# Attention on one core: the product with the values as one piece of 512 columns instead of two pieces of 256

## The chip, the cores and the metric

The kernel runs on one core of a Trainium2 chip. The metric is the time of one execution in microseconds (us) on the device. Before the change it is 794.53 us, the median of 3 runs (794.26 to 796.26).

## What is computed

Two transformer layers over 8 sequences of 512 tokens with 128 features. The change touches only the attention of the first layer (16 heads of 8 features), here cut to its core:

```python
Q = lora_linear(x, Wq, ...).reshape(N, S, HEADS, HEAD_DIM)   # N=8, S=512, 16 heads of 8
K = lora_linear(x, Wk, ...)...
V = lora_linear(x, Wv, ...)...
energy = einsum('nqhd,nkhd->nhqk', Q, K) / sqrt(HEAD_DIM)
attn = softmax(energy, axis=-1)
out = einsum('nhqk,nkhd->nqhd', attn, V)
```

Beside it the first layer has a mixture of 8 experts, and the second layer a linear attention and a quantised feed-forward part. Both come after the attention in time.

## The kernel before

The attention runs from about 67 us to 432 us of the span. It is a loop over 8 **batches** (one sequence each, `n`). A batch is 4 **groups** of 4 heads (`r`), a group is 4 blocks of 128 keys (`t`), and one block of one group is a **unit** (`u = 4 r + t`, so a batch has units 0 to 15). The order of the work on each engine is written out by hand; semaphores join the engines, and each engine takes its instructions strictly in the order of the program.

In a unit TensorE (PE) issues four **pairs**, `i` = 0 to 3, one per head:

- `maximum` (L922): scores of 128 queries against 512 keys, for the row maximum, worked two groups (8 units) ahead. It waits until VectorE (DVE) has reduced the bank of three such products earlier (`mx_read`). DVE's **reduction** (L1056) takes the maximum over the 512 columns, and DVE does four of them per unit.
- `scores` (L940): scores of 128 keys against 512 queries, with the maximum folded in. It waits until ScalarE (ACT) has read the bank of three such products earlier (`exp_done`). ACT's **exponential** (L1030) writes `PR`.

Each kind has three banks of PSUM in turn (`TURNS`). The two products of a pair use different rows of the array and run side by side.

The product with the values (`results`, L953) of the unit before goes behind the third and the fourth pair: half 0 (256 of 512 queries, four heads in four column strips) behind pair 2, half 1 behind pair 3. Half 0 waits for the four exponentials of that unit, and where the unit before was the first of a group (so in units 1, 5, 9 and 13) also until ACT has copied the finished group out of its bank (`copy_group`, L1018, behind the exponentials of units 0, 4, 8 and 12).

Some units carry more on PE. Four **transpositions** with float32 input stand one behind each pair in units 2, 7, 10 and 14 (`turn_group`, L815) and 3 (`turn_batch`, L823); unit 4 has four projections, two behind pair 2 and two behind pair 3 (`project`, L831). In units 0, 6, 8 and 12 a small transposition of the maxima (`turn_maxima`, L932) stands between pair 2 and the product with the values. It waits for GpSimd (POOL), which splits the maxima into two bfloat16 parts (L861, L863) once DVE has reduced the last block of a group. DVE does further, behind a unit's four reductions, `copy_maxima` (L1063) in units 0, 6, 8 and 12 and `scale_group` (L848, L850) in units 2, 7, 10 and 14. `turn_group` of unit 7 waits for the `copy_maxima` of unit 6, `turn_batch` of unit 3 for the `scale_group` of unit 2, and the projections for ACT's `copy_batch` (L838), behind the exponentials of unit 3.

Of the kernel before, what the change touches and what calls it, by code (L numbers as in the profile page):

```python
# [16 lines left out]
NB, S, D = 8, 512, 128  # L17
TOK = NB * S
TPB = S // P
NT = NB * TPB  # L20
H, HD = 16, 8
QUAD, GRP = 4, 4
# [82 lines left out]
def wait(eng, s, count):  # L105

    if not (isinstance(count, int) and count <= 0):
        eng.wait_ge(s, count)
# [652 lines left out]
def attention_phase(nc, ctx, A, g, blocks):  # L761
# [3 lines left out]
    PS, X, K2, Q2, VB, PR, WT, ident, identb, SLOT, XS, XNORM, stacked = (g[k] for k in (  # L765
        'PS', 'X', 'K2', 'Q2', 'VB', 'PR', 'WT', 'ident', 'identb', 'SLOT', 'XSORT', 'XNORM', 'stacked'))
# [9 lines left out]
    UNITS = GRP * TPB  # L776
    AHEAD = 2 * TPB
    SCB, OB, MB = 3, 6, 7
# [10 lines left out]
    s_made, exp_done, pv_done, o_copied, o_turned, inverted, o_scaled = (sem("c_" + n) for n in (  # L789
        's_made', 'exp_done', 'pv_done', 'o_copied', 'o_turned', 'inverted', 'o_scaled'))  # L790
    f_turned, f_copied, y_made, y_copied, y_added = (sem("c_" + n) for n in ('f_turned', 'f_copied', 'y_made', 'y_copied', 'y_added'))

    def batches(eng, body):

        for n in range(NB):
            body(n, n % 2, n // 2, n == 0, n == NB - 1)

    def ahead(n, par, u):

        return (n, par, u + AHEAD) if u + AHEAD < UNITS else (n + 1, 1 - par, u + AHEAD - UNITS)  # L800
# [53 lines left out]
    with nc.Block() as block:  # L854
        @block.gpsimd
        def _(pool):
            def split_maxima(k):
                n, r = k // GRP, k % GRP
                pool.wait_ge(mx_read, QUAD * (UNITS * n + TPB * (r + 1)))
                wait(pool, m_turned, k - 1)  # L860
                nc.gpsimd.tensor_copy(MHL[:, r % 2, 0, :, :], MX[:, r % 2, :, :]).then_inc(mx_high, 1)  # L861
                pool.wait_ge(mx_high, k + 1)
                nc.gpsimd.tensor_tensor(MHL[:, r % 2, 1, :, :], MX[:, r % 2, :, :], MHL[:, r % 2, 0, :, :],  # L863
                                        ALU.subtract).then_inc(mx_split, 1)

            def scatter(t):
                pool.indirect_dma_start(out=XS[:, :], out_offset=bass.IndirectOffsetOnAxis(ap=SLOT[:, t:t + 1], axis=0),  # L867
                                        in_=XNORM[:, t, :], in_offset=None,
                                        bounds_check=SLOTS - 1, oob_is_err=True).then_inc(scattered, 16)

            AT_ONCE = 6
            split_maxima(0)
            split_maxima(1)
            place_tokens(nc, pool, g)
            pool.wait_ge(g['cleared'], 16)
            for k in range(2, GRP * NB):
                for t in range(min(NT, AT_ONCE * (k - 2)), min(NT, AT_ONCE * (k - 1))):
                    scatter(t)
                split_maxima(k)
                if k % GRP == 2 and k > GRP:  # L880
                    add_output(pool, k // GRP - 1)
            pool.wait_ge(scattered, 16 * NT)
# [31 lines left out]
        @block.tensor  # L914
        def _(pe):
            def maximum(n, par, u, j):

                r, t = u // TPB, u % TPB
                k = QUAD * (UNITS * n + u) + j
                wait(pe, mx_read, k - TURNS + 1)  # L920
                strip = slice(STRIP * (j // PAIR), STRIP * (j // PAIR) + PARTS)
                nc.tensor.matmul(PS[:, k % TURNS, :], Q2[strip, par, r, j % PAIR, t * P:(t + 1) * P], K2[strip, par, r, :],  # L922
                                 start=True, stop=True).then_inc(mx_made, 1)

            def turn_maxima(n, r):

                pe.wait_ge(mx_split, GRP * n + r + 1)

                wait(pe, o_scaled, GRP * n + r - 2)
                if r == 2:  # L930
                    wait(pe, y_copied, n)
                nc.tensor.transpose(PS[0:2 * QUAD * TPB, MB, 0:P // 2].bitcast(BF16), MHL[:, r % 2, :, :, :].rearrange(  # L932
                    "p c j t -> p (c j t)"), identb[:, :]).then_inc(m_turned, 1)

            def scores(n, par, u, i):
                r, t = u // TPB, u % TPB
                k = QUAD * (UNITS * n + u) + i
                wait(pe, exp_done, k - TURNS + 1)
                strip = slice(STRIP * (HEAD[i] // PAIR), STRIP * (HEAD[i] // PAIR + 1))
                nc.tensor.matmul(PS[:, SCB + k % TURNS, :], K2[strip, par, r, t * P:(t + 1) * P],  # L940
                                 Q2[strip, par, r, HEAD[i] % PAIR, :], start=True, stop=True).then_inc(s_made, 1)

            def results(n, par, u, half):

                r, t = u // TPB, u % TPB
                if half == 0:
                    pe.wait_ge(exp_done, QUAD * (UNITS * n + u + 1))
                    if t == 0:
                        wait(pe, o_copied, GRP * n + r)
                q = slice(half * S // 2, (half + 1) * S // 2)  # L950
                for j in range(QUAD):
                    k = t * VW + 9 * (QUAD * r + j)
                    mm = nc.tensor.matmul(PS[32 * j:32 * j + 32, OB, q], VB[:, par, k:k + 32], PR[:, u % 2, j, q],  # L953
                                          start=(t == 0 and half == 0), stop=(t == TPB - 1 and half == 1))
                if half == 1:
                    mm.then_inc(pv_done, 1)

            def earlier_results(n, par, u, first, half):

                if u > 0:  # L960
                    results(n, par, u - 1, half)
                elif not first:
                    results(n - 1, 1 - par, UNITS - 1, half)

            def body(n, par, q, first, last):
                for u in range(UNITS):
                    r, t = u // TPB, u % TPB
                    more = not (last and u + AHEAD >= UNITS)
                    mx = ahead(n, par, u)
                    if t == 0:  # L970
                        pe.wait_ge(m_placed, 16 * M_DMAS * (GRP * n + r + 1))
                    if u + AHEAD == UNITS and more:
                        pe.wait_ge(stacked[1 - par], 16 * STACK_DMAS * (q + 1 + par))
                    for i in range(QUAD):
                        if more:
                            maximum(*mx, i)
                        scores(n, par, u, i)
                        if u == GROUP_TURNED[r] and r > 0:
                            turn_group(pe, n, r - 1, i, maxima=not (last and r == GRP - 1))
                        if u == GROUP_TURNED[0] and not first:  # L980
                            turn_group(pe, n - 1, GRP - 1, i)
                        if u == 3 and not first:
                            turn_batch(pe, n - 1, i)
                        if u == 4 and i >= 2 and not first:
                            project(pe, n - 1, 2 * i - 4)
                            project(pe, n - 1, 2 * i - 3)
                        if u == MAXIMA_TURNED[r] and i == 2 and not (last and r == GRP - 1):
                            turn_maxima(n if r < GRP - 1 else n + 1, (r + 1) % GRP)
                        if i >= 2:
                            earlier_results(n, par, u, first, i - 2)  # L990

            def count_experts():

                pe.wait_ge(routes.oh_made, 1)
                nc.tensor.matmul(PS[:, OB, 0:(NT + 1) * E], routes.before[:, :], routes.ohb[:, :], start=True, stop=False)
                for d in range(1, NT + 1):
                    mm = nc.tensor.matmul(PS[:, OB, d * E:(NT + 1) * E], routes.allone[:, :], routes.ohb[:, 0:(NT + 1 - d) * E],
                                          start=False, stop=(d == NT))
                mm.then_inc(routes.counted, 1)

            pe.wait_ge(stacked[0], 16 * STACK_DMAS)
            for u in range(AHEAD):
                for j in range(QUAD):
                    maximum(0, 0, u, j)
                if u == TPB:
                    turn_maxima(0, 0)
                if u == 2:
                    count_experts()
            pe.wait_ge(routes.counts_copied, 1)
            batches(pe, body)  # L1010
            results(NB - 1, 1, UNITS - 1, 0)
            results(NB - 1, 1, UNITS - 1, 1)

        @block.scalar
        def _(act):
# [725 lines left out]
```

## Time and profile before

| | |
|---|---|
| median of 3 runs | 794.53 us (794.26 to 796.26) |
| profiled execution, its own time | 795.55 us |
| its span | 793.8 us |
| PE busy | 700.1 us (88%) |
| DVE busy | 623.0 us (78%) |
| ACT busy | 485.5 us (61%) |
| period of one batch of the attention | 45.63 us |
| granted clock of PE in it | 1.00 |

The profile is one execution. Busy time of PE is modelled from pipelined matmuls, whose records overlap; how fast PE really goes is read from the distances between the starts of instructions. A float32 matmul leaves two records, so the four matmuls of a half are eight records of L953. In a timeline a row is a run of like instructions: its start, its length and its count.

### The profile page before, as it was taken

The page shows a single profiled execution, that of the slowest core. Times are in us where ns is not written, and L with a number is a line of the kernel's source. Part 1 is how long each engine was busy: PE and PEld are TensorE (multiplying, and loading weights), DVE is VectorE, ACT ScalarE, POOL GpSimd, SP SyncE. Part 2 cuts the span into 40 slices and gives each one's busy share as a digit, 9 for nine tenths or more (in the row PEclk, how much of TensorE's full clock was granted, in tenths as well). Part 3 has the DMA queues.
Part 4 walks back from the last instruction along what each step waited for, and adds up shares of the span by engine and source line. Part 5 has one row for each costly group of instructions (what it writes and reads, how often), then busy time and mean ns, then how long its engine had stood idle before and what let it go on. Part 6 is the DMA issues. An engine that isn't in the chain of part 4 may idle for free. (4 is left out here: it accounts for less than half of the span.)

```text
span 793.8 us, 15036 instructions
## 1 busy us (share of the span) xinstructions
PE 700.1 (88%) x5473; PEld 394.4 (50%) x5473; DVE 623.0 (78%) x1268; ACT 485.5 (61%) x974; POOL 179.9 (23%) x263
## 2 busy tenths in 40 slices
PE   5979999999999999999999999926788798797895
PEld 3622223233333333333334999924676576585684
DVE  7779998989999898989951566434789878879874
ACT  4704787888788888878887444413354454454551
POOL 5704752000000100001010000045533523524100
PEclk9966999999999999999999999966698898989996
DMA  4661221111110101111010122100000000001000
GB/s 150 193 198 50 95 72 64 32 56 33 56 33 19 52 19 57 33 56 32 2 46 7 54 62 63 55 24 13 13 5 24 14 18 24 13 14 28 1 14 26
DMA packets 39544, 36.18 MB, mean 46 GB/s; under 512 B 5672, under 2 KB 35112, under 8 KB 39472
## 3 DMA queue, kind: packets, MB, share of 16 engines
q1 hardware_dynamic: 30816, 22.43, 9.4%
q10 hardware_dynamic: 6608, 8.61, 3.8%
q0 software_dynamic: 2048, 4.20, 1.7%
q8 instruction: 44, 0.72, 0.4%
q14 instruction: 28, 0.23, 0.1%
HBM read 19.09 MB, written 13.50 MB: 41 GB/s over the span
## 5 line engine op out<-in xcount | busy, mean ns | idle before, releaser
L1056 DVE TENSOR_REDUCE c_MX<-PS 128x1 f32<-128x512 f32 x512 | 318.4, 681 | 28.9 <-PE PS L922 26.8
L1030 ACT ACTIVATE PR<-PS 128x512 f32<-128x512 f32 x512 | 279.9, 608 | 72.9 <-PE PS L940 70.3
L922 PE MATMUL PS<-K,ARENA 48*128 48x512 bf16 x512 | 181.5, 399 | 10.8 <-DVE c_MX L1056 4.5
L940 PE MATMUL PS<-ARENA,K 64*128 64x512 bf16 x512 | 175.6, 388 | 0.0
L953 PE MATMUL PS<-PR,VB 128*32 128x256 f32 x2048 | 164.7, 392 | 1.8 <-ACT PR L1030 0.5
L922 PEld LDWEIGHTS PS<-K,ARENA 48*128 48x128 bf16 x512 | 43.1, 94 | 148.0 <-DVE c_MX L1056 109.2
L953 PEld LDWEIGHTS PS<-PR,VB 128*32 128x32 f32 x2048 | 41.6, 108 | 51.1 <-issue 38.6
L861 POOL CAST c_MHL<-c_MX 128x16 bf16<-128x16 f32 x32 | 6.3, 198 | 267.5 <-DVE c_MX L1056 267.4
L617 PE MATMUL PS<-b_XBT,ARENA 128*128 128x128 f32 x468 | 59.0, 276 | 0.0
L1230 POOL DMA_INDIRECT WALL<-results_sorted,d_slots x32 | 36.7, 1148 | 90.3 <-DVE d_slots L1530 81.9
L617 PEld LDWEIGHTS PS<-b_XBT,ARENA 128*128 128x128 f32 x468 | 55.4, 192 | 0.1
L940 PEld LDWEIGHTS PS<-ARENA,K 64*128 64x128 bf16 x512 | 42.9, 93 | 15.6 <-ACT PR L1030 9.7
L696 DVE TENSOR_TENSOR b_HT<-PS,b_SG 128x384 f32<-128x384 f32 x39 | 21.7, 558 | 36.1 <-PE PS L617 31.9
L815 PE MATMUL PS<-ident,c_OS 128*128 128x128 f32 x128 | 41.1, 325 | 1.4 <-DVE c_MT L1063 0.4
L1449 ACT COPY WALL<-PS 128x256 f32<-128x256 f32 x32 | 11.9, 372 | 45.7 <-PE PS L1332 45.7
L1332 PE MATMUL PS<-ident,ARENA 128*128 128x128 f32 (+1 forms) x96 | 18.8, 311 | 20.4 <-DVE ARENA L176 20.4
L867 POOL DMA_INDIRECT tokens_sorted<-XNORM,SLOT x32 | 31.8, 992 | 10.9 <-issue 9.6
L629 PE MATMUL PS<-WALL,b_HT 128*128 (+1 forms) x234 | 32.6, 275 | 0.1
L815 PEld LDWEIGHTS PS<-ident,c_OS 128*128 128x128 f32 x128 | 17.6, 138 | 29.8 <-issue 29.8
L1347 PE MATMUL PS<-WF,WALL 128*128 128x128 f32 (+1 forms) x192 | 30.6, 301 | 0.6 <-ACT WALL L1450 0.6
L670 ACT COPY b_YB<-PS 128x128 f32<-128x128 f32 x39 | 10.4, 267 | 33.0 <-PE PS L629 33.0
L629 PEld LDWEIGHTS PS<-WALL,b_HT 128*128 128x128 f32 (+1 forms) x234 | 29.2, 192 | 0.3 <-issue 0.3
(226 smaller groups left out, 1123.7 us busy)
## 6 DMA issues: line engine op xcount, KB each, us to landing
WALL<-in_experts ACTq DMA_DIRECT2D x8, 576.0 KB, 3.8
qk_parts<-TURNS SPq DMA_DIRECT2D x8, 512.0 KB, 3.2
ARENA<-qk_parts SPq DMA_DIRECT2D x96, 32.0 KB
K<-qk_parts SPq DMA_DIRECT2D x48, 64.0 KB
tokens_sorted<-zeros ACTq DMA_DIRECT2D x1, 2496.0 KB, 11.5
b_XB<-tokens_sorted SPq DMA_DIRECT2D x39, 64.0 KB, 1.9
results_sorted<-b_YB SPq DMA_DIRECT2D x39, 64.0 KB, 1.5
VB<-V SPq DMA_DIRECT2D x8, 288.0 KB
```

Source lines behind the costliest of these rows:

```text
L617: mm = nc.tensor.matmul(PS[:, bank + b % 2, c * P:(c + 1) * P], WGU[:, b % 2, k + c * P:k + (c + 1) * P], XBT[:, b % 2, :], start=True, st ...
L629: mm = nc.tensor.matmul(PS[:, YBK + b % 2, 0:D], HT[0:w, b % 2, c * P:(c + 1) * P], WALL[0:w, ds(experts[b], 1), k:k + P].rearrange("p a h ...
L696: nc.vector.tensor_tensor(HT[:, b % 2, :], PS[:, UB + b % 2, 0:IP], SG[:, b % 2, :], ALU.mult).then_inc(h_made, 1)
L815: tr = nc.tensor.transpose(PS[:, MB, t * P:(t + 1) * P], OS[:, t * P:(t + 1) * P], ident[:, :])
L867: pool.indirect_dma_start(out=XS[:, :], out_offset=bass.IndirectOffsetOnAxis(ap=SLOT[:, t:t + 1], axis=0), in_=XNORM[:, t, :], in_offset=None,
L922: nc.tensor.matmul(PS[:, k % TURNS, :], Q2[strip, par, r, j % PAIR, t * P:(t + 1) * P], K2[strip, par, r, :], start=True, stop=True).then_ ...
L940: nc.tensor.matmul(PS[:, SCB + k % TURNS, :], K2[strip, par, r, t * P:(t + 1) * P], Q2[strip, par, r, HEAD[i] % PAIR, :], start=True, stop ...
L953: mm = nc.tensor.matmul(PS[32 * j:32 * j + 32, OB, q], VB[:, par, k:k + 32], PR[:, u % 2, j, q], start=(t == 0 and half == 0), stop=(t == ...
L1030: nc.scalar.activation(PR[:, u % 2, HEAD[j], :], PS[:, SCB + k % TURNS, :], ACT.Exp, scale=float(HD) ** -0.5).then_inc(exp_done, 1)
L1056: nc.vector.tensor_reduce(MX[:, r % 2, j, t:t + 1], PS[:, k % TURNS, :], AX.X, ALU.max, negate=True).then_inc(mx_read, 1)
L1230: pool.indirect_dma_start(out=YG[:, t, :], out_offset=None, in_=YS[:, :], in_offset=bass.IndirectOffsetOnAxis(ap=slots[:, t:t + 1], axis=0 ...
L1347: mm = nc.tensor.matmul(y, HT[0:w, t % 2, c * P:(c + 1) * P], WF[0:w, (2 * IC + c) * P:(2 * IC + c + 1) * P], start=False, stop=(c == IC - 1))
```

## The change

`results` no longer takes a half: it issues its four matmuls over all 512 columns at once, and stands behind pair 2 only. The wait for the exponentials, the wait for the copied group and the signal `pv_done` stay; the signal now comes with the one piece, ahead of pair 3.

```diff
-            def results(n, par, u, half):
+            def results(n, par, u):
                 r, t = u // TPB, u % TPB
-                if half == 0:
-                    pe.wait_ge(exp_done, QUAD * (UNITS * n + u + 1))
-                    if t == 0:
-                        wait(pe, o_copied, GRP * n + r)
-                q = slice(half * S // 2, (half + 1) * S // 2)
+                pe.wait_ge(exp_done, QUAD * (UNITS * n + u + 1))
+                if t == 0:
+                    wait(pe, o_copied, GRP * n + r)
                 for j in range(QUAD):
                     k = t * VW + 9 * (QUAD * r + j)
-                    mm = nc.tensor.matmul(PS[32 * j:32 * j + 32, OB, q], VB[:, par, k:k + 32], PR[:, u % 2, j, q],
-                                          start=(t == 0 and half == 0), stop=(t == TPB - 1 and half == 1))
-                if half == 1:
-                    mm.then_inc(pv_done, 1)
+                    mm = nc.tensor.matmul(PS[32 * j:32 * j + 32, OB, :], VB[:, par, k:k + 32], PR[:, u % 2, j, :],
+                                          start=(t == 0), stop=(t == TPB - 1))
+                mm.then_inc(pv_done, 1)
...
-                        if i >= 2:
-                            earlier_results(n, par, u, first, i - 2)
+                        if i == 2:
+                            earlier_results(n, par, u, first)
...
-            results(NB - 1, 1, UNITS - 1, 0)
-            results(NB - 1, 1, UNITS - 1, 1)
+            results(NB - 1, 1, UNITS - 1)
```

What stands on PE at the two places of which the prediction speaks (L951 is L953 of before). First unit 6 of the first batch, from its pair 2 on, then the first pair of unit 7 with its transposition. Before:

```order
L922 MATMUL PS<-K,ARENA 128x512 [waits c_mx_read]
L940 MATMUL PS<-ARENA,K 128x512 [waits c_exp_done]
L932 MATMUL PS<-identb,c_MHL 32x128 [waits c_mx_split]
L953 MATMUL PS<-PR,VB 32x256 [waits c_exp_done]
L953 MATMUL PS<-PR,VB 32x256 x3
L922 MATMUL PS<-K,ARENA 128x512 [waits c_mx_read]
L940 MATMUL PS<-ARENA,K 128x512 [waits c_exp_done]
L953 MATMUL PS<-PR,VB 32x256 x4
L922 MATMUL PS<-K,ARENA 128x512 [waits c_mx_read]
L940 MATMUL PS<-ARENA,K 128x512 [waits c_exp_done]
L815 MATMUL PS<-ident,c_OS 128x128 [waits c_m_copied,c_o_copied]
```

Now, at the same place:

```order
L922 MATMUL PS<-K,ARENA 128x512 [waits c_mx_read]
L940 MATMUL PS<-ARENA,K 128x512 [waits c_exp_done]
L932 MATMUL PS<-identb,c_MHL 32x128 [waits c_mx_split]
L951 MATMUL PS<-PR,VB 32x512 [waits c_exp_done]
L951 MATMUL PS<-PR,VB 32x512 x3
L922 MATMUL PS<-K,ARENA 128x512 [waits c_mx_read]
L940 MATMUL PS<-ARENA,K 128x512 [waits c_exp_done]
L922 MATMUL PS<-K,ARENA 128x512 [waits c_mx_read]
L940 MATMUL PS<-ARENA,K 128x512 [waits c_exp_done]
```

Pair 3 stands behind the whole piece instead of behind half of it, and unit 7's first pair follows pair 3 at once. The second place is unit 5 of the same batch, from its pair 2 on, where the product also waits for the copied group. Before:

```order
L922 MATMUL PS<-K,ARENA 128x512 [waits c_mx_read]
L940 MATMUL PS<-ARENA,K 128x512 [waits c_exp_done]
L953 MATMUL PS<-PR,VB 32x256 [waits c_o_copied,c_exp_done]
L953 MATMUL PS<-PR,VB 32x256 x3
L922 MATMUL PS<-K,ARENA 128x512 [waits c_mx_read]
L940 MATMUL PS<-ARENA,K 128x512 [waits c_exp_done]
L953 MATMUL PS<-PR,VB 32x256 x4
```

Now:

```order
L922 MATMUL PS<-K,ARENA 128x512 [waits c_mx_read]
L940 MATMUL PS<-ARENA,K 128x512 [waits c_exp_done]
L951 MATMUL PS<-PR,VB 32x512 [waits c_o_copied,c_exp_done]
L951 MATMUL PS<-PR,VB 32x512 x3
L922 MATMUL PS<-K,ARENA 128x512 [waits c_mx_read]
L940 MATMUL PS<-ARENA,K 128x512 [waits c_exp_done]
```

The waits are on the same instructions as before; what has moved is the second half, from behind pair 3 to ahead of it.

## Rows read from the trace of the kernel before

**Rows 1.** The page: busy time of the engines, and the reductions' group.

```profile
PE 700.1 (88%) x5473; PEld 394.4 (50%) x5473; DVE 623.0 (78%) x1268; ACT 485.5 (61%) x974; POOL 179.9 (23%) x263
...
L1056 DVE TENSOR_REDUCE c_MX<-PS 128x1 f32<-128x512 f32 x512 | 318.4, 681 | 28.9 <-PE PS L922 26.8
```

**Rows 2.** Busy time by stretch, one batch: length, then each engine; PEclk.

```profile
294.43:340.06 45.63, 44.51 (x420) 14.75 (x417) 42.01 (x77) 37.57 (x71) 2.93 (x9) 1.00 0.13 39
```

**Rows 3.** Timeline of PE around the end of unit 8.

```profile
320.18 0.39 PE L922 MATMUL PS<-K,ARENA 48*128 48x512 bf16 x1
...
320.50 0.64 PE L953 MATMUL PS<-PR,VB 128*32 128x256 f32 x8
321.07 0.39 PE L922 MATMUL PS<-K,ARENA 48*128 48x512 bf16 x1
...
321.30 0.38 PE L922 MATMUL PS<-K,ARENA 48*128 48x512 bf16 x1
```

**Rows 4.** Timeline of PE in unit 13.

```profile
331.72 0.40 PE L953 MATMUL PS<-PR,VB 128*32 128x256 f32 x4
...
332.92 0.64 PE L953 MATMUL PS<-PR,VB 128*32 128x256 f32 x8
```

**Rows 5.** Chain of waits, second layer: two records of a 352-column float32 matmul.

```profile
584.54 0.59 PE PS L1319 x2
```

**Rows 6.** Timeline of all engines in unit 12.

```profile
328.68 3.67 DVE L1056 TENSOR_REDUCE c_MX<-PS 128x1 f32<-128x512 f32 x6
...
330.01 0.39 PE L922 MATMUL PS<-K,ARENA 48*128 48x512 bf16 x1
...
330.57 0.23 PE L932 MATMUL PS<-identb,c_MHL 128*32 128x128 bf16 x1 [0.17 <-POOL c_MHL L863]
...
331.16 0.39 PE L922 MATMUL PS<-K,ARENA 48*128 48x512 bf16 x1
...
331.48 0.64 PE L953 MATMUL PS<-PR,VB 128*32 128x256 f32 x8
331.62 0.60 ACT L1030 ACTIVATE PR<-PS 128x512 f32<-128x512 f32 x1 [0.32 <-PE PS L940]
```

**Rows 7.** Timeline of ACT behind unit 12's exponentials.

```profile
332.19 0.59 ACT L1018 COPY c_OS<-PS 128x512 f32<-128x512 f32 x1
```

**Rows 8.** Timeline of DVE in unit 1: its last three reductions.

```profile
298.25 1.88 DVE L1056 TENSOR_REDUCE c_MX<-PS 128x1 f32<-128x512 f32 x3
```

**Rows 9.** Timeline from unit 2's last reduction into unit 3.

```profile
302.28 0.69 DVE L1056 TENSOR_REDUCE c_MX<-PS 128x1 f32<-128x512 f32 x1 [0.36 <-PE PS L922]
...
303.00 0.39 PE L922 MATMUL PS<-K,ARENA 48*128 48x512 bf16 x1
...
303.43 0.69 DVE L1056 TENSOR_REDUCE c_MX<-PS 128x1 f32<-128x512 f32 x1
...
303.51 0.33 PE L823 MATMUL PS<-ident,c_OT 128*128 128x128 f32 x1
303.77 0.39 PE L922 MATMUL PS<-K,ARENA 48*128 48x512 bf16 x1
```

**Rows 10.** Timeline from unit 3's last reduction into unit 4.

```profile
305.93 0.69 DVE L1056 TENSOR_REDUCE c_MX<-PS 128x1 f32<-128x512 f32 x1 [0.44 <-PE PS L922]
...
306.45 0.58 ACT L838 COPY c_OF<-PS 128x512 f32<-128x512 f32 x1
...
307.41 0.71 PE L831 MATMUL PS<-SW,c_OF 128*128 128x128 f32 x4
308.05 0.64 PE L953 MATMUL PS<-PR,VB 128*32 128x256 f32 x8
```

**Rows 11.** Timeline from unit 6's last two reductions into unit 7.

```profile
314.18 1.28 DVE L1056 TENSOR_REDUCE c_MX<-PS 128x1 f32<-128x512 f32 x2
...
315.61 0.69 DVE L1056 TENSOR_REDUCE c_MX<-PS 128x1 f32<-128x512 f32 x1
...
315.72 0.30 PE L815 MATMUL PS<-ident,c_OS 128*128 128x128 f32 x1
```

**Rows 12.** Timeline of DVE: the last reduction of unit 7.

```profile
318.11 0.69 DVE L1056 TENSOR_REDUCE c_MX<-PS 128x1 f32<-128x512 f32 x1 [0.44 <-PE PS L922]
```

More of the change, by code:

```diff
@@ L941, in scores, with earlier_results @@
                                  Q2[strip, par, r, HEAD[i] % PAIR, :], start=True, stop=True).then_inc(s_made, 1)
-            def results(n, par, u, half):
+            def results(n, par, u):
                 r, t = u // TPB, u % TPB
-                if half == 0:
-                    pe.wait_ge(exp_done, QUAD * (UNITS * n + u + 1))
-                    if t == 0:
-                        wait(pe, o_copied, GRP * n + r)
-                q = slice(half * S // 2, (half + 1) * S // 2)
+                pe.wait_ge(exp_done, QUAD * (UNITS * n + u + 1))
+                if t == 0:
+                    wait(pe, o_copied, GRP * n + r)
                 for j in range(QUAD):
                     k = t * VW + 9 * (QUAD * r + j)
-                    mm = nc.tensor.matmul(PS[32 * j:32 * j + 32, OB, q], VB[:, par, k:k + 32], PR[:, u % 2, j, q],
-                                          start=(t == 0 and half == 0), stop=(t == TPB - 1 and half == 1))
-                if half == 1:
-                    mm.then_inc(pv_done, 1)
-            def earlier_results(n, par, u, first, half):
+                    mm = nc.tensor.matmul(PS[32 * j:32 * j + 32, OB, :], VB[:, par, k:k + 32], PR[:, u % 2, j, :],
+                                          start=(t == 0), stop=(t == TPB - 1))
+                mm.then_inc(pv_done, 1)
+            def earlier_results(n, par, u, first):
                 if u > 0:
-                    results(n, par, u - 1, half)
+                    results(n, par, u - 1)
                 elif not first:
-                    results(n - 1, 1 - par, UNITS - 1, half)
+                    results(n - 1, 1 - par, UNITS - 1)
             def body(n, par, q, first, last):
```

## The prediction

> **What bounds the kernel now.** I read the page first: over the span PE is the busiest engine with 88%, DVE comes second with 78% [rows 1]. The change touches the attention alone, so I then took one batch of it by itself. It lasts 45.63 us, with PE busy for 44.51, DVE for 42.01 and ACT for 37.57, at a granted clock of 1.00 [rows 2]. Two engines are near their limit, and a modelled busy time doesn't say which one sets the pace, so the rest is read from the starts in the timelines.
>
> DVE's reductions follow each other 0.60 us apart: the last three of unit 1 are a run of 1.88 us of which one is 0.68 long, (1.88 - 0.68) / 2 [rows 8]. A unit thus needs 2.40 us of DVE. `copy_maxima` adds 0.24 (the reduction behind it starts 0.84 after the last one, 314.78 to 315.61 [rows 11]) and `scale_group` 0.55 (302.28 to 303.43 is 1.15 [rows 9]). A batch of 64 reductions, 4 and 4 of these takes DVE 38.4 + 1.0 + 2.2 = 41.6 us. That is a floor for the change, 4.0 us under what a batch takes.
>
> PE alone: a pair behind a pair costs 0.22 (321.07 to 321.30), a pair before another kind of matmul 0.32 (320.18 to 320.50), a half of the values' product 0.57 (320.50 to 321.07) [rows 3], and a transposition before a pair 0.26 (303.51 to 303.77 [rows 9]). A unit without transpositions is 0.22 + 0.22 + 0.32 + 0.57 + 0.32 + 0.57 = 2.22 us of PE, under DVE's 2.40; one with four is 4 x 0.58 + 1.14 = 3.46, over it. So neither engine bounds a batch alone; only three banks lie between them, and what counts are the loops that go from one engine to the other and back once per unit.
>
> **The loops.** I measure a unit from the start of its last reduction to that of the next unit. The steps:
>
> - pair 3 to the start of its reduction, DVE idle: 0.43 (303.00 to 303.43 [rows 9]); to its exponential: 0.46 (331.16 to 331.62 [rows 6]).
> - start of a reduction to the pair that waits for its bank: 0.73. Unit 11's last reduction is the second of the run from 328.68, so starts at 329.28, and pair 2 of unit 12 starts at 330.01. The small transposition, by way of POOL, starts at 330.57, which is 1.29 behind it [rows 6].
> - pair 2 to 3: now 0.32 + 0.57 where nothing else waits.
>
> Now the loop of a plain unit is 0.73 + 0.32 + 0.57 + 0.43 = 2.05, and that through POOL 1.29 + 0.01 + 0.57 + 0.43 = 2.30. Both are shorter than DVE's 2.40 and so cost nothing. Half 1 stands outside them, behind pair 3, where it covers the time that these round trips take.
>
> **The change, part by part.** *The piece.* In a half the second four records start 0.24 behind the first (331.48 [rows 6] to 331.72 [rows 4]), and 0.33 later the next pair starts. A pair's 0.32 against 0.22 shows that 0.10 of it is the change to another kind of matmul. Two records of 352 float32 columns take 0.59, so 0.84 ns a column and record [rows 5], which is 0.215 for 256 and 0.43 for 512. The whole piece is then 0.24 + 0.33 + 2 x 0.215 = 1.00; I take 0.99 to 1.00. Its ends: 0.96 if the 0.03 beyond the columns vanishes from the first four, 1.14 if everything doubles.
>
> *What PE saves:* 0.15 per unit in the product, and 0.10 for pair 3, which is followed by a pair instead of the product, in the 11 units without transpositions: 11 x 0.25 + 5 x 0.15 = 3.5 us of PE per batch.
>
> The tiling page of the Trainium skill (TensorEngine Tiling (Array Packing), Tiling Modes, Key Properties) says that a change of the tiling mode drains TensorE, and speaks for this change: it halves such changes per unit. The 0.32 against 0.22 agrees with it. By that rule alone the change would bring what the first rival below gives; by the rows it depends on where pair 3 comes.
>
> *What moves:* pair 3 comes 0.43 later behind pair 2 in every unit. The loops grow by that, and units are worked through one by one:
>
> - Units 0 and 12 (POOL): 1.29 + 0.01 + 0.99 + 0.43 = 2.72 for 2.40 now. +0.32 each, 0.64.
> - Units 1 and 13 (`copy_group`): pair 3 to exponential 0.46, the copy behind it 0.48, from the copy to the product 0.73 (332.19 [rows 7] to 332.92 [rows 4]), then 0.99: 2.66. The 0.48 is the pitch of exponentials, an estimate from 331.62 to 332.19 (0.57), where the copy also waited for half 1, which ended about 332.05. DVE's floor there is 2.40 + 0.24. 0.05 for both.
> - Units 2, 10 and 14 (transpositions): PE's own chain from pair 3 to pair 3, 0.22 + 3 x 0.58 + 0.99 = 2.95. Now unit 2 takes 302.28 - 299.45 = 2.83 [rows 8, 9]. +0.12 each, 0.36.
> - Unit 3: the first transposition waits for `scale_group`, 1.23 behind the last reduction (302.28 to 303.51 [rows 9]); then 0.26 + 0.58 + 0.58 + 0.99 + 0.43, together 4.07. Now 305.93 - 302.28 = 3.65 [rows 9, 10]. +0.42.
> - Unit 4: exponential 0.46, `copy_batch` 0.48, 0.73 to the projections (taken as for the other copy), 0.64 for two of them (307.41 to 308.05 [rows 10]), 0.99: 3.30. Units 5 and 6: the second two projections push pair 0 of unit 5 back, ACT has six more operations of 0.48 between its last exponentials of units 4 and 5, pair 2 of unit 6 waits some 0.70 for the last of them, then 0.32 + 0.01 + 0.99 + 0.43: 0.46 + 2.88 + 0.70 + 1.75 = 5.79 from pair 3 of unit 4, so 5.36 from its reduction. Units 4 to 6 are 8.66. Now they are 314.78 - 305.93 = 8.85 [rows 10, 11]: here half 1, gone from behind the projections, gives 0.19 back.
> - Unit 7: the transposition waits for `copy_maxima`, 315.72 - 314.78 = 0.94 [rows 11]; then 1.42 + 0.99 + 0.43 = 3.78. Now 318.11 - 314.78 = 3.33 [rows 11, 12]. +0.45.
> - Units 8, 9, 11 and 15: DVE has `copy_maxima` or `scale_group` before or in them, 2.64 to 2.95 us; the loops are 2.73 at most where the floor is 2.95, and 2.66 in unit 9. No change.
>
> A batch: 0.64 + 0.05 + 0.36 + 0.42 - 0.19 + 0.45 = +1.73 us, to 47.4.
>
> Nothing queued elsewhere gets late: `pv_done` comes earlier than now, for ACT's next `PR` and for SP's loads of the next batch.
>
> **The sum.** Six full batches, 1 to 6: 10.4. Batch 0 has no transpositions in units 2 to 4; its second half has 0.32 + 0.03 + 0.24, its first one 0.45 for unit 7 less little: 1.0. Batch 7: first half 0.32 + 0.02 + 0.12 + 0.42 - 0.19 + 0.45 = 1.1; its second half has no maxima and paces by ACT and PE, where I take half a batch's loss, 0.9 (ends 0 and 1.8). Together 13.4 us. On the profiled execution's own 795.55 us that gives 809.0; it lies 1.0 above the median, so a median of 808.0.
>
> **Rivals.** *PE's queue decides (faster).* PE is busy for 97% of a batch [rows 2]. If its length of work were the limit, the 3.5 us would be saved in each of 8 batches, 28 us, within DVE's 4.0: 767. Against it: plain units have 2.22 us of PE and yet DVE's 2.40 runs through. It would decide if pair 3's delay met no empty bank. The Trainium skill's rule on draining (TensorEngine Tiling (Array Packing), Tiling Modes, Key Properties) points this way. Half of it, 781, if PE's stalls were shorter than I read. 12% for both.
>
> *A wash (no change).* DVE's floor hides the delays, or the piece is cheaper. The piece would have to take 0.83 or less: 1.73 over some 11 loops with the piece in them is 0.16. Two rows speak against, since 2 x 0.43 are columns alone. 792 to 797; 5%.
>
> *The piece doubles (slower still).* At 1.14, 0.15 more in 11 loops, 7.3 batches: +12, so 820. For it speaks only that the trace has no such piece; a half's 0.10 for a change of kind and two fixed starts speak against. 13%. With 0.96 it is -2.4, 805.6.
>
> **How the numbers follow.** The forecast, 804 to 813 us, has 58%; between 797 and 804, if some loops have slack that I did not see, 12%; 820 and its neighbourhood 13%, the wash 5%, faster 12%. Its own range is 804 to 813; the 80% range is 799 to 821. A difference under 0.3% (2.4 us) can't be told here from none. Faster 0.12, same 0.05, slower 0.83.
>
> **What would show it.** In the profile after: pair 2 to pair 3 in a plain unit 1.31 instead of 0.89; the piece 0.99; a batch of 47.4, with DVE still busy for 42.0 of it; unit 3 at 4.07 and unit 7 at 3.78 between last reductions; DVE's idle time before L1056 up from 28.9 us [rows 1] by some 13. Wrong would be the forecast if a batch took less than 45.6 or the piece were far from 0.99.

## The result, and the profile after

The changed kernel takes 806.34 us, the median of 4 runs (804.73 to 809.72), against 794.40 us before (794.26 to 796.26). The ratio is 1.015, with a 95% interval of 1.0115 to 1.0186: slower by 11.9 us, where 13.5 was forecast (808.0, range 799 to 821).

The page after. Columns as in [rows 1]; L1052 is L1056 of before, L951 the product with the values.

```profile
span 804.5 us, 12988 instructions
PE 686.9 (85%) x4449; PEld 370.7 (46%) x4449; DVE 622.5 (77%) x1268; ACT 480.0 (60%) x974; POOL 180.9 (22%) x263
...
L1052 DVE TENSOR_REDUCE c_MX<-PS 128x1 f32<-128x512 f32 x512 | 320.8, 681 | 42.5 <-PE PS L922 39.4
L951 PE MATMUL PS<-PR,VB 128*32 128x512 f32 x1024 | 137.5, 607 | 2.7 <-ACT PR L1026 0.7
```

PE is busy for 13.2 us less than in [rows 1], and the kernel is slower. DVE does the same work, but its idle time before the reductions went from 28.9 us to 42.5, nearly all of it waiting for L922, the products for the maxima. These 13.6 us are where the loss shows.

The same batch as in [rows 2], over one period (length, PE, PE's weight loads, DVE, ACT, POOL, granted clock):

```profile
302.61:349.96 47.35, 43.36 (x288) 12.05 (x288) 41.88 (x77) 36.83 (x70) 2.94 (x9) 1.00 0.12 37
```

A batch takes 47.35 us instead of 45.63, at the same clock of 1.00, with DVE busy for the same time (42.01 before).

Unit 12, which answers to [rows 6]:

```profile
338.53 3.07 DVE L1052 TENSOR_REDUCE c_MX<-PS 128x1 f32<-128x512 f32 x5
...
340.42 0.23 PE L932 MATMUL PS<-identb,c_MHL 128*32 128x128 bf16 x1 [0.17 <-POOL c_MHL L863]
340.43 1.08 PE L951 MATMUL PS<-PR,VB 128*32 128x512 f32 x8
341.44 0.39 PE L922 MATMUL PS<-K,ARENA 48*128 48x512 bf16 x1
...
341.87 0.69 DVE L1052 TENSOR_REDUCE c_MX<-PS 128x1 f32<-128x512 f32 x1 [0.27 <-PE PS L922]
```

Unit 11's last reduction is the second of the run, so it starts at 339.13. POOL's round trip ends 1.29 later, as before; then the piece holds pair 3 for 1.01 instead of 0.58, and the last reduction starts 0.43 behind it. Together 2.74 us, and DVE sat idle, where in [rows 6] its run of six reductions goes through.

From unit 2's last reduction through unit 3, which answers to [rows 9] and [rows 10]:

```profile
311.40 0.69 DVE L1052 TENSOR_REDUCE c_MX<-PS 128x1 f32<-128x512 f32 x1 [0.47 <-PE PS L922]
...
312.50 2.11 DVE L1052 TENSOR_REDUCE c_MX<-PS 128x1 f32<-128x512 f32 x3
312.63 0.33 PE L823 MATMUL PS<-ident,c_OT 128*128 128x128 f32 x1 [0.69 <-DVE c_OT L850]
...
314.06 1.07 PE L951 MATMUL PS<-PR,VB 128*32 128x512 f32 x8
315.06 0.39 PE L922 MATMUL PS<-K,ARENA 48*128 48x512 bf16 x1
...
315.48 0.69 DVE L1052 TENSOR_REDUCE c_MX<-PS 128x1 f32<-128x512 f32 x1 [0.87 <-PE PS L922]
```

The transposition starts 1.23 behind the reduction in both kernels. Before, half 1 ran in the meantime; now PE waits 0.69 us for it. Behind it everything that is left of the unit follows in a row, and the last reduction starts 4.08 us after the last one, of which DVE waited 0.87. Unit 7, which answers to [rows 11] and [rows 12]:

```profile
323.26 1.51 DVE L1052 TENSOR_REDUCE c_MX<-PS 128x1 f32<-128x512 f32 x2
...
324.82 0.67 DVE L1052 TENSOR_REDUCE c_MX<-PS 128x1 f32<-128x512 f32 x1
...
325.04 0.30 PE L815 MATMUL PS<-ident,c_OS 128*128 128x128 f32 x1 [0.77 <-DVE c_MT L1059]
...
327.86 0.69 DVE L1052 TENSOR_REDUCE c_MX<-PS 128x1 f32<-128x512 f32 x1 [0.87 <-PE PS L922]
```

Unit 6's last reduction starts at 324.08 (the second of the run), the transposition 0.96 later with PE idle for 0.77, and unit 7's last reduction after 3.78 us, where [rows 11] and [rows 12] have 3.33.

**The rest of the kernel.** The first instruction of the experts' part starts 13.10 us later:

```profile
432.81 0.30 PE L613 MATMUL PS<-ident,b_XB 128*128 128x128 f32 x1 [0.96 <-PEq L854]
```

before, and after:

```profile
445.91 0.30 PE L613 MATMUL PS<-ident,b_XB 128*128 128x128 f32 x1 [0.96 <-PEq L854]
```

The span, however, grew by 10.7 only. The second layer gave 2.4 us back. Two stretches of equal work, before:

```profile
519.30:600.00 80.70, 51.94 (x273) 41.37 (x274) 50.30 (x126) 29.26 (x56) 38.55 (x42) 0.73 0.06 15
519.30:793.80 274.50, 208.61 (x1233) 167.72 (x1233) 205.33 (x455) 121.65 (x245) 92.81 (x95) 0.84 0.06 16
```

and after:

```profile
532.40:613.10 80.70, 49.59 (x276) 39.30 (x276) 53.31 (x128) 30.50 (x58) 41.52 (x44) 0.77 0.06 15
532.40:804.50 272.10, 205.99 (x1233) 165.46 (x1233) 205.44 (x455) 121.78 (x245) 93.75 (x95) 0.85 0.06 17
```

PE runs the same 1233 records, but in the first 80.7 us its granted clock was 0.77 on average instead of 0.73: it went between its two levels (1.00 and 0.50) at other moments of the work. Nothing in this part was changed. In part this differs from one execution to the next: 14 further runs of the kernel before, made beside experiments 1 to 3, take 793.86 to 801.56 us, the longer ones at a mean clock of 0.922 or 0.923, the others at 0.927 to 0.930. In part it seems to go with the kernel: three of the four runs of the changed kernel had 0.932 and five of the ten runs of experiment 2 had 0.932 or 0.933, which none of the 21 runs of the kernel before beside the experiments reached. Why is not shown. So experiments are compared below by the length of a batch, at a clock of 1.00 in all of them, and by the median time with its ratio where there is one.

### The profile page after: what moved, and what is told of

It reads as the page before. It is cut to its first block and busy times, and to the rows that moved or that the text cites. A ratio compares the mean times of both kernels' runs of the same rounds, so it can differ in the third digit from the quotient of the medians.

```text
span 804.5 us, 12988 instructions
## 1 busy us (share of the span) xinstructions
PE 686.9 (85%) x4449; PEld 370.7 (46%) x4449; DVE 622.5 (77%) x1268; ACT 480.0 (60%) x974; POOL 180.9 (22%) x263
## 5 line engine op out<-in xcount | busy, mean ns | idle before, releaser
L1052 DVE TENSOR_REDUCE c_MX<-PS 128x1 f32<-128x512 f32 x512 | 320.8, 681 | 42.5 <-PE PS L922 39.4
L922 PE MATMUL PS<-K,ARENA 48*128 48x512 bf16 x512 | 182.8, 399 | 21.4 <-DVE c_MX L1052 11.9
L951 PE MATMUL PS<-PR,VB 128*32 128x512 f32 x1024 | 137.5, 607 | 2.7 <-ACT PR L1026 0.7
L922 PEld LDWEIGHTS PS<-K,ARENA 48*128 48x128 bf16 x512 | 40.9, 94 | 194.7 <-DVE c_MX L1052 171.1
L940 PEld LDWEIGHTS PS<-ARENA,K 64*128 64x128 bf16 x512 | 40.5, 93 | 17.0 <-ACT PR L1026 12.1
L1445 ACT COPY WALL<-PS 128x256 f32<-128x256 f32 x32 | 11.9, 372 | 44.8 <-PE PS L1328 44.8
L951 PEld LDWEIGHTS PS<-PR,VB 128*32 128x32 f32 x1024 | 21.2, 108 | 22.8 <-issue 15.9
L670 ACT COPY b_YB<-PS 128x128 f32<-128x128 f32 x39 | 10.4, 267 | 33.1 <-PE PS L629 33.1
```

Of the source, the lines that this page charges most:

```text
L951: mm = nc.tensor.matmul(PS[32 * j:32 * j + 32, OB, :], VB[:, par, k:k + 32], PR[:, u % 2, j, :], start=(t == 0), stop=(t == TPB - 1))
L1052: nc.vector.tensor_reduce(MX[:, r % 2, j, t:t + 1], PS[:, k % TURNS, :], AX.X, ALU.max, negate=True).then_inc(mx_read, 1)
```

## The experiments

The theory: pair 3 now comes a whole piece behind pair 2, which lengthens every loop from DVE, ACT or POOL back to PE that passes through the product, and the piece no longer stands where these round trips are waited for. Rivals: the long instructions themselves do harm wherever they stand; the length of PE's queue decides; the loss is spread evenly over the pieces.

**Experiment 1: the move without the merging.** The two halves stand together behind pair 2 (against the kernel before).

```diff
-                        if i >= 2:
-                            earlier_results(n, par, u, first, i - 2)
+                        if i == 2:
+                            earlier_results(n, par, u, first, 0)
+                            earlier_results(n, par, u, first, 1)
```

> The two halves of 256 columns both stand behind pair 2, back to back, with nothing between: the change's move without its merging. My theory (what costs is that pair 3 comes later behind pair 2, and the merging itself saves a little): two halves together take three distances of 0.24 and one of 0.33, 1.05 us, where the one piece takes 0.99; pair 3 comes 0.06 later than in the changed kernel in about 11 loops of a batch, so a batch of 48.0 us (changed kernel 47.36, before 45.63) and about 811 us. Rival, the long instructions of 512 columns are what holds the other engines up, wherever they stand: the batch goes back to about 45.6 and the time to about 795.

Measured: 810.61 us over 4 runs, with a median of 795.84 for the 14 runs of the kernel before beside it (also beside experiments 2 and 3), ratio 1.0156 (1.0109 to 1.0203). The batch takes 47.42 us:

```profile
303.27:350.69 47.42, 43.43 (x416) 16.42 (x416) 41.91 (x77) 36.81 (x71) 2.92 (x9) 1.00 0.13 37
```

PE's timeline in it (start, length), pair 2, the sixteen records of two halves, pair 3:

```profile
301.03 0.39 PE L922 MATMUL PS<-K,ARENA 48*128 48x512 bf16 x1
...
301.35 1.07 PE L953 MATMUL PS<-PR,VB 128*32 128x256 f32 x16
302.35 0.39 PE L922 MATMUL PS<-K,ARENA 48*128 48x512 bf16 x1
```

The halves together take 1.00 us, as the one piece does. With instructions of 256 columns the whole loss is there (1.79 us a batch against 1.72), so it is the place and not the length of the instructions. The size forecast for it was off: three distances of 0.24 between fours were to make 1.05. The 0.14 us that the change saves PE in the product (2 x 0.57 against 1.00) thus comes from nothing standing between the two halves, and not from the merging; the merging itself is worth 0.07 us a batch.

**Experiment 2: the merging without the delay.** The one piece stands behind pair 3 (against the changed kernel).

```diff
-                        if i == 2:
+                        if i == QUAD - 1:
                             earlier_results(n, par, u, first)
```

> The one piece of 512 columns stands behind pair 3 instead of pair 2: the merging without the delay of pair 3. My theory: the round trips that start at pair 3 (POOL's maxima, the copied group, scale_group) are covered again by the piece, but the gap of 1.31 us now lies between pair 3 and the next pair 0; worked out, 2.47 us in plain units, 3.31 in those with transpositions, 3.7 in unit 7, together 45.9 us a batch and about 797 us. Rival, PE's length of work decides (3.5 us a batch saved): 42 to 43 us a batch, about 770 us. Rival, one piece costs the same wherever it stands: 47.4 and 806.

Measured: 794.17 us over 10 runs (792.82 to 803.47), ratio 0.9983 (0.9945 to 1.002), no difference from the kernel before. The batch:

```profile
294.68:340.30 45.62, 42.78 (x292) 12.52 (x288) 41.77 (x77) 37.24 (x71) 2.93 (x9) 1.00 0.13 38
```

The same piece, one pair later, gives the whole loss back, as forecast (45.9); it doesn't give a gain, although PE is busy for 1.73 us less than in [rows 2]. From a unit's pair 0 to the next unit's, plain units take 2.49 to 2.59 us, those with transpositions 3.32 and unit 7 3.65, where 2.47, 3.31 and 3.7 had been worked out. The gap now lies between pair 3 and the next unit's pair 0:

```profile
326.17 1.07 PE L951 MATMUL PS<-PR,VB 128*32 128x512 f32 x8
...
327.17 0.39 PE L922 MATMUL PS<-K,ARENA 48*128 48x512 bf16 x1
...
327.59 0.69 DVE L1052 TENSOR_REDUCE c_MX<-PS 128x1 f32<-128x512 f32 x1 [0.34 <-PE PS L922]
```

Here no round trip is waited for behind the last reduction of unit 14, but DVE is 0.34 us idle before unit 15's first one. The rival of PE's queue (42 to 43 us) falls, and so does the rival that one piece costs the same wherever it stands (47.4).

**Experiment 3: halves in two units only.** The changed kernel with the order of before in units 3 and 7.

```diff
+    HALVED = (3, 7)
...
-                        if i == 2:
-                            earlier_results(n, par, u, first)
+                        if u in HALVED and i >= 2:
+                            earlier_results(n, par, u, first, i - 2)
+                        elif u not in HALVED and i == 2:
+                            earlier_results(n, par, u, first)
```

> The changed kernel, but in units 3 and 7 of each batch the product stands again in two halves behind pairs 2 and 3. My theory of single loops: unit 7 goes from 3.77 back to 3.33; unit 3 goes from 4.07 to 3.65, but its half 1 pushes the projections of unit 4 back (3.22 to about 3.5), so a batch gains 0.44 + 0.10 and takes 46.8 us; about 802.5 us. Rival, the loss is spread evenly over the pieces: 2 of 16 undone give 0.2, a batch of 47.15, about 804.8.

Measured: 804.27 us, ratio 1.0081 (1.0045 to 1.0117); a batch of 47.00:

```profile
299.45:346.45 47.00, 43.21 (x306) 12.31 (x304) 42.12 (x78) 36.94 (x70) 2.92 (x9) 1.00 0.13 38
```

The single units did what was forecast: between last reductions unit 3 takes 3.65 (from 4.08) and unit 4 3.54 (from 3.22), unit 7 3.34 (from 3.77). But the batch gained 0.35 and not 0.54. Most of the rest was given back in units 8 and 9, which went from 2.89 and 2.54 to 2.95 and 2.65. In both it is PE that the reductions wait for (L923 is L922 of before, L1058 the reduction):

```profile
323.88 0.39 PE L923 MATMUL PS<-K,ARENA 48*128 48x512 bf16 x1
...
325.03 0.39 PE L923 MATMUL PS<-K,ARENA 48*128 48x512 bf16 x1
...
325.45 2.48 DVE L1058 TENSOR_REDUCE c_MX<-PS 128x1 f32<-128x512 f32 x4
...
329.48 0.39 PE L923 MATMUL PS<-K,ARENA 48*128 48x512 bf16 x1
...
329.90 0.69 DVE L1058 TENSOR_REDUCE c_MX<-PS 128x1 f32<-128x512 f32 x1
```

Half 1, back behind pair 3 of unit 7, puts pair 0 of unit 8 1.15 us behind that pair (323.88 to 325.03), where it is 0.59 in the changed kernel, and unit 8's first reduction starts as soon as this pair allows (0.42 later), 1.15 behind unit 7's last one instead of 1.10. The last reduction of unit 9 likewise follows its pair 3, which stands behind a piece. Undoing one stall gives only what the next wait leaves. An even spread (0.2) underestimates it, single loops added up (0.5) overestimate it.

**Experiment 4: the one piece where it had done well.** The kernel before with one piece behind pair 3 in units 2, 3, 4 and 7, halves elsewhere.

```diff
+    WHOLE = (2, 3, 4, 7)
...
-                        if i >= 2:
+                        if u not in WHOLE and i >= 2:
                             earlier_results(n, par, u, first, i - 2)
+                        elif u in WHOLE and i == 3:
+                            earlier_results(n, par, u, first)
```

> The kernel before, but in units 2, 3, 4 and 7 of each batch the product is one piece behind pair 3; halves elsewhere. These are the units where the kernel with the piece behind pair 3 everywhere had shorter or equal units than the kernel before (units 2 to 6 together 15.17 against 15.34 us, units 7 and 8 6.14 against 6.28). My theory of loops: the same gains here, none of the losses of the other units, a batch of 45.3 us, about 792.5 us. Rival, the length of PE's work decides: 4 x 0.15 less, 45.0. Rival, gains in a unit are lost again in the next: 45.6.

Measured, one run: 794.58 us, with 795.82 to 801.57 for the kernel before beside it. The batch:

```profile
292.21:337.09 44.88, 43.88 (x386) 14.15 (x386) 41.62 (x77) 37.40 (x71) 2.92 (x9) 1.00 0.13 40
```

0.75 us less than before. That is 0.4 more than forecast, and nearer to the rival by which the length of PE's work decides (45.0) than to the loops (45.3). From a unit's pair 0 to the next unit's, units 2, 4 and 7 take 0.14 less each, which is what one piece saves PE, and all other units but unit 3 are as before. Unit 3 takes 0.33 less (3.32 for 3.65): its first transposition no longer waits some 0.19 for `scale_group` (in [rows 9] it starts 0.51 behind pair 0, not 0.32), since unit 2's piece fills that time. So, in these units, PE's work does decide, and a piece behind pair 3 pays where it fills the unit (those with transpositions and projections). A batch shows it; one run can't say it of the whole time.

**Experiment 5: POOL's round trip taken off unit 0.** The changed kernel with the maxima's transposition of unit 0 in unit 1.

```diff
-    MAXIMA_TURNED = (0, 6, 8, 12)
+    MAXIMA_TURNED = (1, 6, 8, 12)
```

> The changed kernel, but the small transposition of the maxima of unit 0 stands in unit 1, so that POOL's round trip no longer lies between the last reduction and the product of unit 0. My theory of single loops: unit 0 goes from 2.74 to about 2.5 us between last reductions, but the first transposition of unit 2 now waits for the copy of these maxima as that of unit 7 does, and unit 2 goes from 2.95 to about 3.77; a batch of 47.36 - 0.3 + 0.8 = 47.9 us. Rival, POOL's wait alone is what holds unit 0 and nothing follows: 47.1.

Measured, one run: 815.02 us; the batch:

```profile
304.81:352.73 47.92, 43.47 (x290) 12.12 (x289) 42.00 (x77) 37.03 (x71) 2.93 (x9) 1.00 0.12 37
```

47.92 against 47.9 forecast. Unit 0 fell from 2.74 to 2.48, unit 2 rose from 2.95 to 3.77, the length of unit 7, for the same reason. The rival that nothing follows (47.1) falls. A loop has gone and another one has come, each with its own price.

**Experiments 6 and 7: the four transpositions together.** If going over to another kind of matmul costs 0.10 us and the units with transpositions are those that PE fills, they are the place to save. The four transpositions of a unit stand behind pair 1, in experiment 6 in the kernel before (halves), in experiment 7 in the changed one.

```diff
-                        if u == GROUP_TURNED[r] and r > 0:
-                            turn_group(pe, n, r - 1, i, maxima=not (last and r == GRP - 1))
-                        if u == GROUP_TURNED[0] and not first:
-                            turn_group(pe, n - 1, GRP - 1, i)
-                        if u == 3 and not first:
-                            turn_batch(pe, n - 1, i)
+                        for t4 in range(TPB if i == 1 else 0):
+                            if u == GROUP_TURNED[r] and r > 0:
+                                turn_group(pe, n, r - 1, t4, maxima=not (last and r == GRP - 1))
+                            if u == GROUP_TURNED[0] and not first:
+                                turn_group(pe, n - 1, GRP - 1, t4)
+                            if u == 3 and not first:
+                                turn_batch(pe, n - 1, t4)
```

> The kernel before (halves behind pairs 2 and 3), but the four transpositions of a group or batch stand together behind pair 1 instead of one behind each pair. My theory: the units with transpositions are the only ones that PE bounds (3.46 us), and each pair followed by a lone transposition pays the change of kind twice; together they cost 0.32 - 0.22 + 3 x 0.11 + 0.26 = 0.69 instead of 1.44, such a unit takes 2.9, and a batch about 43.5 us against 45.63: about 779 us. Rival: the gap of 0.9 us that they make between pairs 1 and 2 empties DVE's banks as the one piece does, and the batch stays at 45 to 46, 790 to 797 us.

> The changed kernel (one piece behind pair 2) with the four transpositions together behind pair 1. My theory: the first transposition's waits stay on the loop, but only 0.59 us of transpositions lies behind them; unit 3 is 1.23 + 0.59 + 0.32 + 0.99 + 0.43 = 3.56 (4.08 now), unit 7 3.27 (3.77), units 2, 10 and 14 2.7 (2.95); a batch of 45.5 us, 2 us over the same with halves. Rival, the loss by the one piece came from its combination with the transpositions: then 43.5, as with halves.

Experiment 6: 775.71 us (774.97 to 782.02), ratio 0.9745 (0.969 to 0.980), with a median of 798.70 for the 7 runs of the kernel before beside it (also beside experiments 4, 5 and 7). It is faster than both kernels. The batch, and four transpositions in unit 3 with the pairs around them:

```profile
282.94:326.25 43.31, 42.03 (x424) 13.80 (x416) 41.55 (x77) 37.19 (x72) 2.93 (x9) 1.00 0.13 41
```

```profile
291.59 0.38 PE L922 MATMUL PS<-K,ARENA 48*128 48x512 bf16 x1
...
292.13 0.66 PE L823 MATMUL PS<-ident,c_OT 128*128 128x128 f32 x4 [0.16 <-DVE c_OT L850]
...
292.72 0.39 PE L922 MATMUL PS<-K,ARENA 48*128 48x512 bf16 x1
```

Four transpositions take 0.59 us from start to the next pair, as worked out, where each alone takes 0.26 and puts what follows its pair 0.10 later. From pair 0 to the next unit's pair 0, units 2, 7, 10 and 14 take 2.91 us, where 2.9 was forecast, and unit 3 takes 3.14. Not all of it is the changes of kind: the edit also moves what the transpositions wait for from behind pair 0 to behind pair 1. Unit 7 saves 0.73 where units 2, 10 and 14 save 0.55, and the other 0.2 is its wait for the copied maxima, which has gone. Experiment 7: 796.65 us in one run, and the batch:

```profile
295.54:341.09 45.55, 40.27 (x290) 11.33 (x288) 41.74 (x78) 36.28 (x70) 2.92 (x9) 1.00 0.13 39
```

45.55 against 45.5 forecast. With the one piece behind pair 2 the batch is 2.24 us longer than with halves, though PE is busy for 1.76 us less. So the loss by the one piece is there with the transpositions together too; it is even larger than with single ones (1.72).

## Why the prediction was right, and where its sizes were off

The mechanism holds, by the place of the waits in the trace and by experiments 1, 2, 5 and 7. The units, in us between last reductions (where a row has several units, the time of each, but for 5 and 6):

| units | before | forecast | after |
|---|---|---|---|
| 0 and 12, POOL | 2.39 | 2.72 | 2.74 |
| 1 and 13, copied group | 2.62 | 2.66 | 2.67 |
| 2, 10, 14, PE's chain | 2.84, 2.73, 2.84 | 2.95 | 2.95 |
| 3, scaled group | 3.65 | 4.07 | 4.08 |
| 4, projections | 3.12 | 3.30 | 3.22 |
| 5 and 6 together | 5.73 | 5.36 | 5.39 |
| 7, copied maxima | 3.33 | 3.78 | 3.77 |
| 8, 11, 15, DVE's floor | 2.95 | 2.95 | 2.89 |
| 9 | 2.52 | 2.64 | 2.54 |
| a batch | 45.63 | 47.4 | 47.35 |

The forecast of the batch is not the sum of its column, which is 47.6: it was added up from the changes of the units (+1.73), with unit 9 unchanged and unit 10 at +0.12.

- **The piece**: 0.99 to 1.00 forecast, 1.00 measured (314.06 to 315.06 above). In unit 11, a plain one, pair 3 starts 1.32 behind pair 2, where 1.31 was forecast and 0.88 was measured before.
- **Unit 4** was too long by 0.08. I took 0.73 from `copy_batch` to the projections, the time of the copied group. It is 0.63:

```profile
315.51 0.60 ACT L1026 ACTIVATE PR<-PS 128x512 f32<-128x512 f32 x1 [0.98 <-PE PS L940]
...
316.01 0.58 ACT L838 COPY c_OF<-PS 128x512 f32<-128x512 f32 x1
...
316.64 0.71 PE L831 MATMUL PS<-SW,c_OF 128*128 128x128 f32 x4
```

- **DVE's floor** was too high. `scale_group` costs 0.50, not 0.55: the next reduction follows 1.10 behind the last one (311.40 to 312.50 above), where in [rows 9] it had waited for its pair (303.00 plus 0.43). That is why units 8, 11 and 15, which were to stay as they were, got 0.06 shorter. `copy_maxima` costs 0.14, not 0.24: where nothing is waited for, the reduction behind it starts 0.74 after the last one (324.08 to 324.82 above), and the 0.84 of [rows 11] held a wait for the pair too. So unit 9, put at a floor of 2.64, ran at 2.54 (2.52 before), and DVE's own work in a batch is 41.0 us, not 41.6. Unit 10 rose by 0.22 where 0.12 was set. These errors nearly cancel in the batch: that it came within 0.05 us is in part luck.
- **The sum** was right for the six full batches (10.4 forecast, 6 x 1.73 measured) and mis-sized at the ends. By the starts of the last pairs, batch 0 lost 1.4 (1.0 forecast), batch 7's first half 1.1 (as forecast), and its second half, which had been put at half a batch's loss, 0.3 (0.9). In batch 0 some 0.3 of the 0.4 that were missing are its plain units 3, 4 and 6. They took 2.49 to 2.50 instead of 2.39, since the plain loop is now 0.73 + 0.32 + 0.99 + 0.43 = 2.47 and so over DVE's 2.40; the prediction left that out. In the second half of batch 7 no reductions are left. Behind the last pair 0.4 came back. The experts' start moved by 13.1, of which 0.3 lay ahead of the attention's first unit, so the change itself made 12.8 where 13.4 was forecast.
- **The time** came out 1.7 us under the forecast. In the profiled execution it is 806.24 us against the 809.0 forecast for it, and 2.4 of these 2.8 us lie in the second layer, which ran at another clock (0.85 on average for 0.84) and which the prediction had left as it was.
- **The rivals**: over a batch PE's queue doesn't decide (experiments 2 and 7 have less PE work than the kernel before or experiment 6, and no gain); the piece doesn't double; there was no wash.
- The Trainium skill says that a change of tiling mode drains TensorE (TensorEngine Tiling (Array Packing), Tiling Modes, Key Properties). The traces agree with it: what follows a pair starts 0.32 us behind it where the kind changes and 0.22 where it doesn't. Taken alone it points to a gain for this change, and the measurement decides: the time saved lay on an engine that then waited. In the units with transpositions, which PE fills, fewer changes went with a gain of 2.3 us a batch (experiment 6), a small part of it by a wait that had gone.

## What to carry to other kernels

Where two engines hand work to each other over a few banks, the place of a long instruction can count more than its length: here it did best where the other engines' answers are waited for, and did harm between two instructions that feed them. Fewer changes of the kind of matmul paid only in the stretches that PE fills; look for those first, by adding up the starts unit by unit. Loops added up one by one forecast this loss well, but the gain from removing some of them was smaller (0.35 us for 0.54 in experiment 3), since another wait, which they had covered, comes to the surface.

## What was not expected of the hardware

- Two halves of 256 float32 columns issued back to back take 1.00 us, no more than one piece of 512 (1.00), while each alone between pairs takes 0.57: what costs is that they stand apart, not the second instruction.
- The same kernel's runs differ by up to 7.7 us (793.86 to 801.56), with the mean granted clock going from 0.928 to 0.922. The attention's batches, at 1.00 in every profile, have no part in it. What sets the moments at which the clock goes between its levels in the second layer stays open.
